# Fused patch, retention and slot-expert kernel: GELU table loaded at the end of the batch pipeline, the second group's fc1 ahead of the first turn, idle products in the pipeline's last turns

### Which function is being tuned?

```python
h = h + attn(layernorm(h))                          # scores * decay mask, no softmax
z = layernorm(h); xn = rms_norm(z, norm_weight); tok = l2_normalize(xn)
logits = einsum('sd,btd->bst', l2_normalize(slots) * scale, tok)
dispatch_w = softmax(logits, axis=-1)               # over tokens
combine_w  = softmax(logits, axis=-2)               # over slots
y = einsum('btd,bst->bsd', xn, dispatch_w)
y = gelu(einsum('sio,bsi->bso', fc1_weight, y) + fc1_bias)   # 64 x 192 x 768
y = einsum('sio,bsi->bso', fc2_weight, y) + fc2_bias         # 64 x 768 x 192
out = h + einsum('bsd,bst->btd', y, combine_w)
```

### Which lines change?

- Behind its last copy of dispatch weights (g = 15), ScalarE runs a GELU on one element, which loads the GELU table there; before, the table was loaded at the first real GELU, behind the first fc1.
- TensorE runs `up(1)` directly behind `up(0)`, and `turn(0)` behind it; before, `turn(0)` stood between the two.
- `keep_going(n, dst)` runs n products of the identity with itself into a bank of PSUM that nobody reads: 3 ahead of each of the last three `slots_transpose`, 3 ahead of the last `weights_transpose`, 4 ahead of the last `dispatch`, 6 ahead of the first fc1. They stand ahead of the waits of their stage. The helper is moved to the top of TensorE's program.

```diff
--- before.py
+++ after.py
@@ -246,6 +246,7 @@
         pair_ps = [bank(n)[:, 0:D] for n in (2, 3, 4, 5)]
 
         fin_ps = [[bank(n)[0:TOK, 0:D] for n in pair] for pair in ((6, 0), (7, 1))]
+        drain_ps = bank(4)[:, 0:128]
         warm_ps = bank(3)[:, 0:128]
 
         def sem(name):
@@ -450,6 +451,10 @@
 
         @block.tensor
         def _(pe):
+            def keep_going(n, dst):
+                for _ in range(n):
+                    nc.tensor.matmul(dst, ident, ident, start=True, stop=True)
+
             def offsets(ck, wt, dst):
 
                 pe.wait_ge(ld_cols[ck % 2], 16)
@@ -616,6 +621,8 @@
 
             def slots_transpose(g):
 
+                if g >= NG - 3:
+                    keep_going(3, drain_ps)
                 pe.wait_ge(s["raw_done"], g + 1)
                 if g:
                     pe.wait_ge(s["exp1_done"], g)
@@ -624,6 +631,8 @@
                 nc.tensor.transpose(l1_ps, raw[:, g % 2].rearrange("p b s -> p (b s)"), ident[0:TOK, 0:TOK]).then_inc(s["slots_done"], 1)
 
             def weights_transpose(g):
+                if g == NG - 1:
+                    keep_going(3, drain_ps)
                 pe.wait_ge(s["disp_done"], g + 1)
                 pe.wait_ge(s["exp2_done"], g + 1)
                 if g:
@@ -633,6 +642,8 @@
                 nc.tensor.transpose(cT_ps, e2[:, g % 2].rearrange("p b s -> p (b s)"), ident[0:TOK, 0:TOK]).then_inc(s["cT_done"], 1)
 
             def dispatch(g):
+                if g == NG - 1:
+                    keep_going(4, drain_ps)
                 pe.wait_ge(s["dT_taken"], g + 1)
                 pe.wait_ge(s["twice_done"], g + 1)
                 if g:
@@ -650,6 +661,7 @@
                 stage(g)
 
 
+            keep_going(6, drain_ps)
             pe.wait_ge(s["y_taken"], NG)
             pe.wait_ge(s["cT_taken"], NG)
 
@@ -717,14 +729,12 @@
 
             pe.wait_ge(ld_bias, 32)
             pe.wait_ge(y_cleared, 1)
-            def keep_going(n):
-                for _ in range(n):
-                    nc.tensor.matmul(warm_ps, ident, ident, start=True, stop=True)
-
             for q in range(MG):
-                if q:
+                if q >= 2:
                     turn(q - 1)
                 up(q)
+                if q == 1:
+                    turn(0)
                 if q >= 2:
                     turn_back(q - 2)
                 if q == MG - 1:
@@ -733,9 +743,9 @@
                     down(q - 1)
             down(MG - 1)
             turn_back(MG - 2)
-            keep_going(1)
+            keep_going(1, warm_ps)
             turn_back(MG - 1)
-            keep_going(4)
+            keep_going(4, warm_ps)
             pe.wait_ge(yT_taken, MG)
 
             def gather_pair(p):
@@ -1106,6 +1116,8 @@
                     last = nc.scalar.activation(dT[:, g % 2, b, :], dT_ps[:, b, :], ACT.Copy, scale=a2[:, g, b:b + 1])
                 last.then_inc(s["dT_taken"], 1)
                 nc.scalar.activation(combT[:, g, :], cT_ps, ACT.Copy).then_inc(s["cT_taken"], 1)
+                if g == NG - 1:
+                    nc.scalar.activation(gelu_warm, half_neg[0:1, 0:1], ACT.Gelu)
 
             def take_dispatched(g):
                 ac.wait_ge(s["y_done"], g + 1)
```

### What did one profiled run look like?

The page is one execution under the profiler, slowest core; times in us unless marked ns, Lnnn a source line. Parts: engine busy times, 40 slices in busy tenths (PEclk is TensorE's granted clock), DMA queues, the critical chain, the costliest instruction groups (busy, mean ns, idle before and its releaser), DMA issues.

```text
span 468.8 us, 9315 instructions
## 1 busy us (share of the span) xinstructions
PE 410.7 (88%) x3580; PEld 293.2 (63%) x3580; DVE 233.3 (50%) x478; ACT 160.5 (34%) x477; POOL 152.8 (33%) x319
## 2 busy tenths in 40 slices
PE   6999799798699689999999998789999976766894
PEld 2546556758558269999999997344555543433463
DVE  0177999599986357776777664011212111011134
ACT  1084300327021333766767667211121211111143
POOL 0037765777771144546455343000000000000024
PEclk9999999899999969999999996589999999899899
DMA  8982023913002599502320508279999999999997
GB/s 261 355 284 68 2 88 100 327 64 104 3 2 101 165 362 424 245 1 92 103 103 1 190 3 270 93 281 424 423 421 421 420 423 422 421 423 423 367 235 225
DMA packets 28476, 107.13 MB, mean 229 GB/s; under 512 B 4711, under 2 KB 16233, under 8 KB 19275
## 3 DMA queue, kind: packets, MB, share of 16 engines
q1 hardware_dynamic: 26703, 106.36, 59.9%
q0 software_dynamic: 1728, 0.16, 0.7%
HBM read 95.03 MB, written 11.48 MB: 227 GB/s over the span
## 4 chain that ended last, share of the span: by engine, by line
PE 58%; DVE 18%; DMA 14%; issue 4%; ACT 3%; SPq 2%; POOL 0%; POOLq 0%; DVEq 0%; ACTq 0%
DMA arena<-weights 13%; DVE arena L815 11%; PE psum L680 6%; PE psum L565 6%; PE psum L575 5%; PE psum L659 4%; DVE psum L812 4%; PE psum L495 4%; PE psum L705 4%; PE psum L487 3%; PE psum L457 3%; PE psum L614 3%; PE psum L469 3%; PE psum L586 3%; PE psum L595 2%
## 5 line engine op out<-in xcount | busy, mean ns | idle before, releaser
L469 PE MATMUL psum<-arena 128*128 128x128 f32 x540 | 63.8, 278 | 14.0 <-DVE arena L815 10.5
L469 PEld LDWEIGHTS psum<-arena 128*128 128x128 f32 x540 | 61.0, 149 | 19.2 <-DVE arena L815 12.6
L815 DVE TENSOR_TENSOR arena<-arena,psum 128x2304 f32<-128x2304 f32 x27 | 68.9, 2553 | 7.1 <-PE psum L469 6.2
L1364 POOL TENSOR_TENSOR arena<-arena 113x192 f32<-113x192 f32 x15 | 8.6, 591 | 167.0 <-ACT arena L1151 166.9
L962 DVE COPY arena<-psum 128x192 f32<-128x192 f32 x16 | 5.7, 358 | 106.8 <-PE psum L705 106.8
L1139 ACT ACTIVATE arena<-psum 128x768 f32<-128x768 f32 x16 | 13.0, 811 | 116.7 <-PE psum L680 116.7
L659 PE MATMUL psum<-arena 128*32 128x384 f32 (+1 forms) x384 | 38.5, 472 | 15.9 <-issue 15.1
L680 PE MATMUL psum<-arena 128*32 128x384 f32 x512 | 51.9, 524 | 0.0
L705 PE MATMUL psum<-arena 128*32 128x192 f32 x768 | 36.5, 326 | 3.6 <-DMA arena<-weights 3.6
L680 PEld LDWEIGHTS psum<-arena 128*32 128x32 f32 x512 | 19.0, 117 | 27.4 <-issue 27.4
L705 PEld LDWEIGHTS psum<-arena 128*32 128x32 f32 x768 | 26.7, 110 | 11.2 <-issue 4.3
(11 more groups left out here) (159 smaller groups left out, 734.5 us busy)
## 6 DMA issues: line engine op xcount, KB each, us to landing
arena<-weights SPq DMA_DIRECT2D x63, 1152.0 KB, 22.6
far_d<-arena SPq DMA_DIRECT2D x3, 1152.0 KB, 8.2
arena<-far_d SPq DMA_DIRECT2D x3, 1152.0 KB, 5.2
arena<-x_halo SPq DMA_DIRECT2D x2, 1296.0 KB, 11.4
out<-arena SPq DMA_DIRECT2D x7, 336.0 KB
arena<-x_cols SPq DMA_DIRECT2D x2, 1152.0 KB, 7.3
off_d<-arena SPq DMA_DIRECT2D x3, 768.0 KB, 4.3
h_d<-arena SPq DMA_DIRECT2D x2, 1008.0 KB
```

Of the source, the lines that this page charges most:

```text
L469: last = nc.tensor.matmul(acc[:, 128 * n:128 * n + 128], piece(c, wt, slice(128 * half, 128 * half + 128)), ident, is_transpose=True, star ...
L815: nc.vector.tensor_tensor(pixels(prod_v[:, n % PRODS]), window(ck, i, j), bcast_c(tap_w), ALU.mult).then_inc(prod_v_done, 1)
```

### What were the times without the change?

| | |
|---|---|
| median of 3 runs | 469.74 us (468.95 to 470.06) |
| the profiled execution | 470.76 us, span 468.8 us, mean granted TensorE clock 0.954 |
| busy: PE, DVE, ACT, POOL | 88%, 50%, 34%, 33% |
| the pipeline's last dispatch ends, first fc1 begins | 296.0 us, 296.96 us |
| last weight chunk lands | 449.4 us |
| DMA, mean over the span | 229 GB/s |

### What was expected?

The prediction took the weight stream, and when it runs without a hole, to bound the second part. Terms of 2.8, 2.9 and 1.3 us made 7.0 us earlier: 462.8 us forecast, range 461.0 to 467.0 us.

### What happened to the run time?

New time over old: 0.9866, so faster.

The changed kernel took 463.68 us (median of 4 runs, 463.21 to 463.85) against 469.9 us (median of 4 runs, 468.95 to 470.93) for the kernel before: a ratio of 0.9866 with a 95% interval of 0.9843 to 0.9888, so 6.2 us faster, between about 5.3 and 7.4 us. The span of the profiled execution fell from 468.8 to 461.3 us, 7.5 us.

The account below looks back on a forecast made before the run.

Parts of the forecast that it names:

- The stream sets the end: Second part of the kernel: from about 315 us the DMA engines are full at some 420 GB/s, so the weight stream sets the end.
- The idle products keep the full clock: TensorE ahead of and in the first fc1: idle products hold the full clock, where it ran mostly at the half clock.
- The first fc1 gives back 2.9 us: First fc1 on TensorE: 7.0 us, mostly at half clock, against 4.1 us for a later one, so 2.9 us earlier.
- The end of the pipeline gives back 1.3 us: Drain ahead of the first fc1: half clock costs some 4 us; after the products' own time and waits, about 1.3 us remain.
- The hole of 2.8 us goes: DMA engines stand still about 2.8 us between the first two fc1's freed slots; running the second fc1 directly behind removes this.
- The stream passes all of it on: Weight stream to the end of the kernel: all 7.0 us gained ahead of it arrive at the end.
- The sum: Whole kernel: 2.8 us for the hole, 2.9 us for the first fc1, 1.3 us for the drain, together 7.0 us earlier.
- The feared loss: Drain and tail: clock still falls, half-clock products delay the last dispatches by 4 us, about 471.5 us; chance of slower 0.03.

### Why was the prediction right, and which of its terms were off?

**The gain comes from an earlier and gapless weight stream, and the larger part of it from TensorE's clock.** The stream of 75 MB of expert weights is what the second part of the kernel waits for. In the profiled executions the first fc1 began 2.8 us earlier and took 2.8 us less, and the hole of 2.9 us behind it (the DMA engines stood still because no slot of the ring was free) was gone. This brought the stream forward by 8.5 us, the last chunk by 7.7 us and the end of the span by 7.5 us; the median fell from 469.9 to 463.7 us.

**The stream sets the end: right.** 24 more idle products ahead of the first fc1 gave 469.3 us, and the same 24, 5.6 us on TensorE in either place, ahead of the fifth group gave 463.3 us on the same chip. Behind the start of the stream, until its last chunk lands, TensorE has time to spare; ahead of it every microsecond counts.

**The idle products keep the full clock: right, and it is the main cause.** In the kernel before, the granted clock was 1.00 from 278 to 285 us, 0.80 in the microsecond from 285, and 0.50 (1.2 GHz of 2.4) behind it, after TensorE had stood still from 284.63 to 285.53 us. It came back in the window from 302 us, after TensorE had worked without a wait since 296.96 us. Windows of the kernel before (busy us of PE, PEld, DVE, ACT, POOL; clock, DMA share, GB/s):

```profile
285.00:286.00 1.00, 0.47 (x3) 0.41 (x3) 0.07 (x1) 1.00 (x6) 0.92 (x3) 0.80 1.03 415
286.00:287.00 1.00, 1.00 (x6) 1.00 (x7) 0.37 (x2) 0.79 (x6) 0.27 (x1) 0.50 1.06 323
...
302.00:303.00 1.00, 1.00 (x12) 0.32 (x8) 0.00 (x0) 0.00 (x0) 0.00 (x0) 0.67 0.00 0
```

In the changed kernel it stayed at 1.00. Without the products, all else as changed, the clock fell to 0.50 again and the kernel took 469.1 us (10 runs), 5.8 us more than kernels with the products on the same chip. With the products alone, table load and order as before, the kernel took 465.4 us against 471.1 us for the kernel before on that chip, 5.7 us less. The Trainium skill's page "TensorE: Matmul & The Clock Gate", in its Part 1, has it that the clock is throttled by default and that activity releases it, with 1.2 and 2.4 GHz as the idle and the busy state; the two levels and the release by activity are what the rows of this case show.

**The first fc1 gives back 2.9 us: right.** It took 4.2 us (294.13 to 298.33) instead of 7.0 us, 2.8 us less.

**The end of the pipeline gives back 1.3 us: mis-sized, it gave 2.8 us.** The forecast took 4 us of half clock and set 2.7 us of it against the products' own time and the waits for other engines. Measured, the first fc1 began at 294.13 us instead of 296.96 us. The logits of the last group but one began at the same time in both:

```profile
283.04 0.96 PE L614 MATMUL psum<-arena 96*113 96x64 f32 x8
```

```profile
283.00 0.96 PE L619 MATMUL psum<-arena 96*113 96x64 f32 x8
```

From them to the first fc1 it took 13.9 us in both traces without products and 11.1 us in those with the change's products, so the 2.8 us are not scatter. The products run mostly in time in which TensorE had waited for ScalarE. Its waits from 283 to 300 us, in the kernel before and in the changed one:

```profile
PE psum L624 <- ACT arena L1108: 1.8, 2, 0.9
PE psum L642 <- ACT arena L1106: 0.9, 1, 0.9
PE psum L659 <- ACT arena L1116: 0.9, 1, 0.9
```

```profile
PE psum L631 <- ACT arena L1118: 0.4, 2, 0.2
```

The 19 products in this stretch take 4.4 us at the measured 0.23 us each, and the waits shrank from 3.6 to 0.4 us, so by this estimate only 1.2 us of the products were added to the path; with 2.8 us gained, the half clock had cost the 4 us of the forecast. What fills a wait was charged as if it stood on the path. The change runs 22 products, not the 19 of the forecast: three of them stand ahead of this stretch, at 281 us.

**The hole of 2.8 us goes: right in size, too narrow in its reason.** Counted by the time from the first fc1's handing over until the first 5 MB of the stream had moved, it was worth 2.9 us (16.5 against 13.6 us). The forecast gave all of it to the new order and nothing to the early table load. With the products in place either of the two is enough: the 5 MB took 13.6 us with the old order and the early load, and 13.6 us with the new order and the late load. With neither they took 15.1 us. The second fc1 has to be done within about 6 us of the first, the time that two freed slots take to load. It came 3.9 us behind it with both, 5.8 us with the old order alone, 7.1 us with neither; in the kernel before, with the turn and part of the second fc1 at the half clock as well, 8.7 us.

What the hole is worth in the kernel's time is shown less sharply. With the products left out and order and table load as changed, the kernel took 469.1 us against 471.2 us before on the same chip, 2.1 us less, with an interval from about 0.2 to 3.2 us. Of the rest of a hole with the products alone the times show nothing clear: that kernel stood at 0.9867 of the kernel before on its chip, the changed kernel at 0.9866 on its own.

**The stream passes all of it on: nearly.** Up to 50 MB the changed kernel was 8.5 us ahead (5.6 us from the first fc1, 2.9 us from the hole), at the last landing 7.7 us. While the last chunk is still under way the token rows are read back for the final sum, and there the rate falls from some 420 to some 200 GB/s. From that drop to the last landing it took 6.4 us in the kernel before and 7.7 us in the changed one, and between 6.9 and 9.1 us in the others (9.1 us with the products alone, whose last chunk is late for this reason too). What sets this share was not tested and stays open; it moves the end by one to two and a half microseconds.

**The sum: 7.0 us forecast, 6.2 us between the medians, 7.5 us between the profiled executions.** 1.5 us too little for the pipeline's end and 0.8 us lost beside the read-back partly cancel, so part of the closeness is luck. The profiled pair lies at the slow end of the one kernel and at the fast end of the other; the kernel before scatters between 468.95 and 470.93 us, and a part of such scatter is already there ahead of the change: in traces with the same code up to there the first fc1 began between 294.1 and 295.6 us.

**The feared loss did not come.** Slower was to happen if the clock fell in spite of the products. In all six traces that had them ahead of the first fc1 it stayed at 1.00 from 283 to 380 us. In the changed kernel it next fell behind a pause of TensorE of 2.6 us inside the stream, in the kernel before behind one of 3.5 us; that is the stretch in which 5.6 us more of TensorE's work cost nothing.

### What carries over to other kernels?

Where a queue of loads runs full to the end, look for what starts it and for what it waits in its first microseconds: each microsecond of engine time there was a microsecond of this kernel, and 5.6 us of it later were free. Idle products cost little as long as they lie in the waits of TensorE, and there they bought the full clock for the work behind them; which of the 22 are needed was not tried. Two changes that close the same hole are not worth the sum of both: measure each with the other in place.

### What was not expected of the hardware?

- With the products alone TensorE stood still for 2.27 us behind the first fc1 and the clock stayed full, while in the kernel before it fell to 0.50 from 306 us on behind a pause from 303.9 to 306.1 us. The difference that the traces show is the time ahead of the pause: full clock and waits of together 0.9 us from 278 to 299 us in the one, full clock for some 1.3 us in the other (the clock column rises to 0.67 in the window from 302 us and to 1.00 in the next).

```profile
305.00:306.00 1.00, 0.00 (x0) 0.00 (x0) 0.00 (x0) 0.99 (x2) 0.00 (x0) 1.00 0.55 166
306.00:307.00 1.00, 0.88 (x4) 0.88 (x5) 0.00 (x0) 0.07 (x1) 0.00 (x0) 0.54 0.97 396
```

  These are windows of the kernel before. Whether this time is the reason was not tested.
- Changing the table of ScalarE from exp to GELU in the middle of its work cost 1.28 us for the load, and the next instruction began 0.01 us behind it. The copy ahead of it had ended at about 291.78 us, the load began at 291.79 us; the timeline of the changed kernel:

```profile
291.51 0.27 ACT L1118 ACTIVATE arena<-psum 128x113 f32<-128x113 f32 x1
...
291.79 1.28 ACT L1120 ACT_TABLE_LOAD   x1
...
293.08 0.20 ACT L1120 ACTIVATE arena<-arena 1x1 f32<-1x1 f32 x1
```

  The Trainium skill's page "ScalarE: Activation LUTs", under "What ACT_TABLE_LOAD costs", gives about 1283 ns for the load, which agrees, and some 1380 ns more for a drain. No such time lies between these rows; here the measurement decides, and the switch cost 1.3 us.
